# Context loaded in pieces of two chunks by 256 tokens, key weight chunks in between, rounded halves awaited apart

## The chip, the cores and the metric

The kernel runs on one Trainium2 chip with all eight cores. Each core takes one batch element, and the cores exchange nothing. The metric is the device time in microseconds of the slowest core.

## The reference, cut to what matters

Per core, one cross-attention layer and one mixture-of-experts layer, each with a layer norm ahead and a residual around it, all in fp32:

```python
q = layernorm(x) @ Wq + bq; k = ctx @ Wk + bk; v = ctx @ Wv + bv      # 1024 x 512, 16 heads of 32
scores = where(|i - j| <= 128, q @ k.T / sqrt(32), -1e9)
x = x + softmax(scores) @ v @ Wo + bo
sel = sigmoid(layernorm(x) @ expert_sel.T); gates = top4 of 16, normalised
x = x + sum_e gates_e * relu(layernorm(x) @ keys_e) @ values_e        # 16 experts of 128
```

## The kernel before, in words

Every fp32 operand of a matmul is split into a rounded half (fp32r, "hi") and a remainder ("lo"), and every product is three matmuls: hi by hi, lo moving operand by hi weight, hi by lo weight (`PRODUCTS`). ACT makes the hi half with a copy, DVE or POOL the lo half with a subtraction.

The program is one list of steps (`all_steps`), sorted by the times in the table `TIMES`. Each engine walks the list and issues the steps that are its own, so the table sets the order on each engine and nothing else: a step starts when its engine is free and its semaphores are there. The queues are in order.

The start-up is what the change touches. SP issues every load in a fixed order on one queue (L569 context, L560 key weights, L573 tokens, L563 query weights, L566 value weights). The context comes transposed, as eight tiles of 128 tokens with all four 128-row chunks of the model width. The key weights come as four chunks. PE starts with 16 idle products on `k_stage` (L1025), 512 columns each. Then it computes the keys of the first 512 tokens with products of 256 columns (L1016): half 0 (tokens 0 to 255) for chunk 0, 1, 2, 3, then half 1 likewise, each step doing four head groups by three products. That is 96 products. Ahead of chunk 0 of a half PE waits for hi and lo of all its context tiles, and ahead of each chunk of half 0 for the lo half of that weight chunk.

After them PE goes on in a fixed order of jobs: keys of the second 512 tokens for group 0 (L1063, 12 products of 512 columns), transposes of normalised token tiles 0 and 1 (L1053, four products each), keys of group 1, transposes of tiles 2 and 3, keys of groups 2 and 3, queries of groups 0 and 1, and then the attention, in which scores, value projections and transposes of the probabilities alternate. Between tile 3's load and its transpose stand `ln_stats` on DVE (L848 to L850), `ln_rstd` on POOL (L690) and `ln_apply` on DVE (L856). On POOL, `ln_rstd` of tile 3 stands behind the remainder of the first half of the query weights (L682), which needs the rounded half of it from ACT (L740), which needs its load. On DVE, `ln_apply` of tiles 2 and 3 stands behind the second step of the bias and split of the first four key jobs (L861), whose first step is ACT's `round` (L751).

Order of ACT and DVE around the query weights, from the table:

```
ACT   ... round k0, round k1, weight q0, round k2, round k3, round k(0,1), weight q1, round tx0, tx1, ...
DVE   ... evac k0, evac k1, ln_stats 3, evac k2, evac k3, ln_apply 2, ln_apply 3, evac k(0,1), ...
POOL  ... ln_rstd 2, weight_lo q0, ln_rstd 3, weight_lo v0, ...
```

Of the kernel before, what the change touches and what calls it, by code (L numbers as in the profile page):

```python
# [5 lines left out]
ALU = mybir.AluOpType  # L6
# [6 lines left out]
CORES = 8  # L13
P = 128
# [49 lines left out]
WARM = {("first", 0, 0): 16}  # L64
# [5 lines left out]
        "job": (52, 909, 1053, 1197, 1341, 1485, 1629, 1773, 1809, 1845, 1881, 1917, 2009, 2100, 2195, 2238, 2282,  # L70
# [4 lines left out]
        "c_hi": (298, 370, 1012, 1084, 1176, 1248, 1320, 1392),  # L75
        "c_lo": (364, 436, 1078, 1150, 1242, 1314, 1386, 1507),
        "round": (1835, 1892, 2044, 2101, 2212, 2364, 2412, 2577, 2634, 2682, 2948, 3318, 3497, 3766, 6339, 7337,
        7645, 7871, 8115, 8370, 8905, 9681, 11905, 12664),
        "evac": (1967, 2033, 2200, 2266, 2438, 2504, 2564, 2649, 2715, 2775, 3020, 3390, 3570, 4054, 4123, 4571, 5447,
        5761, 6326, 6411, 7409, 7716, 7934, 8177, 8432, 8987, 9756, 10303, 10778, 11173, 12056, 12779),  # L80
        "store": (2045, 2111, 2278, 2344, 2516, 2727, 3098, 3468, 9065, 9834, 12134, 12857),
        "load_weight": (8376, 9881),
        "weight": (620, 760, 850, 940, 1950, 2269, 3223, 3556, 11313, 12024),
        "weight_lo": (686, 826, 916, 1006, 2058, 2835, 3331, 3664, 11918, 12133),
        "load_rest": (3890,),
        "load_tokens": (3796, 3843),
        "ln_stats": (1573, 1674, 1821, 2099, 4470, 5197, 5346, 5869),
        "ln_rstd": (1686, 1787, 1934, 2292, 4763, 5747, 6332, 7152),
        "ln_apply": (1775, 1922, 2332, 2393, 6177, 6675, 6720, 8001),
        "sel_split": (3778,),  # L90
        "score": (3752, 4103, 4511, 4953, 5449, 5894, 6390, 6727, 7093, 7472, 7891, 8397, 8950, 9464, 9881, 10333,
# [5 lines left out]
        "mask": (3828, 3862, 3985, 4019, 4196, 4319, 4367, 4414, 4639, 4687, 4735, 4783, 5046, 5094, 5149, 5298, 5525,  # L97
# [7 lines left out]
        "exp": (3873, 3923, 4030, 4080, 4255, 4378, 4438, 4499, 4698, 4759, 4820, 4881, 5111, 5209, 5506, 5567, 5628,  # L105
# [7 lines left out]
        "invert": (3977, 4278, 4462, 4631, 5016, 5142, 5559, 5638, 6222, 6386, 6394, 6964, 6972, 7354, 7362, 7370,  # L113
# [4 lines left out]
        "norm": (3996, 4042, 4297, 4342, 4482, 4538, 4651, 4707, 5035, 5091, 5161, 5217, 5579, 5635, 5691, 5800, 6242,  # L118
# [154 lines left out]
def build_kernel(nc, x, ctx_in, wq, bq, wk, bk, wv, bv, wo, bo, sel, keys, values, route_scale, out):  # L273
# [14 lines left out]
    with ExitStack() as whole:  # L288
# [267 lines left out]
        with nc.Block() as block:  # L556
            @block.sync
            def _(sp):
# [19 lines left out]
                for t in range(2):  # L578
                    load_c(t)
# [686 lines left out]
```

## Time and profile before

| | us |
|---|---|
| median of three runs | 396.71 (376.28 to 396.78) |
| the profiled execution | 376.66 |
| its span on core 4, the slowest | 374.9 |
| spans of the eight cores | 373.1 to 374.9 |
| PE busy on core 4 | 368.8 (98%) |
| DVE, ACT, POOL busy on core 4 | 279.2, 192.9, 181.3 |

The profiled execution's own time is 1.8 us more than the span of its slowest core. It agrees with the lowest of the three runs within 0.4 us. Start times in the rows count from the start of the span.

### The profile page before, as it was taken

Reading aid. Unit: us, or ns where it says so; the run is one execution under the profiler, and the core shown is the slowest. Engines: PE = TensorE matmul, PEld = TensorE weight load, DVE = VectorE, ACT = ScalarE, POOL = GpSimd, SP = SyncE. Lnnn points to the kernel's source line nnn. Section 1 sums busy time; section 2 is a strip of 40 time slices with the busy share of each in tenths; the row PEclk is TensorE's granted clock in tenths of the full one; section 3 lists DMA queues with packets and bytes.
Section 4 is the critical chain, followed back from the end, with each engine's and each line's share of the span. In section 5 each row is a group of like instructions: output and inputs, shape, how many; then the busy total and the mean of one; then the engine's idle time right before and its main releaser. Section 6 shows DMA issues by size and latency. Waiting matters only on the chain.

```text
span 374.9 us, 7050 instructions; the slowest of 8 cores (373.1 to 374.9 us)
## 1 busy us (share of the span) xinstructions
PE 368.8 (98%) x2235; PEld 294.9 (79%) x2235; DVE 279.2 (74%) x733; ACT 192.9 (51%) x482; POOL 181.3 (48%) x230
## 2 busy tenths in 40 slices
PE   8999999999999999999999999999999999999996
PEld 6978778668787887678887887888878888888884
DVE  2786899988788989977877775386877765566476
ACT  4474656999867966856537643122423233133311
POOL 3242244555446587446466467533335445255421
PEclk9999999999999999999999999999999999999999
DMA  7975700001785592852233123302143342434223
GB/s 211 287 263 214 198 11 3 3 3 71 194 241 128 173 228 74 182 151 56 59 88 110 29 79 148 114 28 84 30 112 74 91 125 79 140 70 125 87 84 112
DMA packets 22676, 42.69 MB, mean 114 GB/s; under 512 B 2800, under 2 KB 5104, under 8 KB 22384
## 3 DMA queue, kind: packets, MB, share of 16 engines
q1 hardware_dynamic: 21776, 40.68, 38.2%
q10 hardware_dynamic: 864, 1.57, 1.1%
q8 instruction: 18, 0.29, 0.3%
q14 instruction: 18, 0.15, 0.1%
HBM read 34.90 MB, written 6.82 MB: 111 GB/s over the span
## 4 chain that ended last, share of the span: by engine, by line
PE 82%; DMA 8%; DVE 2%; SPq 2%; issue 2%; ACT 1%; POOL 1%; DVEq 0%; ACTq 0%; POOLq 0%
PE bank L1196 23%; PE bank L1228 22%; PE bank L1119 10%; PE bank L1063 6%; PE bank L1158 5%; PE bank L1139 5%; PE bank L1073 4%; DMA q_raw<-L_xattn_Wq_dram 3%; PE bank L1105 2%; PE bank L1086 2%; DMA x<-x_dram 2%; DMA x_in<-x_dram 2%; SPq L569 1%; PE bank L1176 1%; PE bank L1168 1%
## 5 line engine op out<-in xcount | busy, mean ns | idle before, releaser
L698 POOL TENSOR_SCALAR probs<-probs,row_inv 128x384 f32<-128x384 f32 (+1 forms) x128 | 71.3, 572 | 67.8 <-DVE row_inv L895 67.8
L992 DVE SCALAR_TENSOR_TENSOR x<-bank,gates,x 128x512 f32<-128x512 f32 x127 | 89.0, 744 | 16.6 <-PE bank L1228 16.0
L767 ACT ACTIVATE probs<-neg_scores,neg_max 128x384 f32<-128x384 f32 (+1 forms) x128 | 74.7, 589 | 10.4 <-DVE neg_max L886 9.4
L886 DVE CUSTOM_DVE_ANT_0 neg_scores<-bank,window 128x384 f32<-128x384 f32 (+1 forms) x128 | 63.0, 517 | 10.4 <-PE bank L1086 7.3
L716 POOL TENSOR_TENSOR values_lo<-raw_expert,values_hi 128x512 fp32r<-128x512 f32 x32 | 41.4, 1293 | 52.3 <-ACT values_hi L805 52.3
L813 ACT ACTIVATE active_hi<-bank 128x512 fp32r<-128x512 f32 x32 | 19.1, 596 | 76.9 <-PE bank L1196 76.5
L716 POOL TENSOR_TENSOR keys_lo<-raw_expert,keys_hi 128x512 fp32r<-128x512 f32 x32 | 41.4, 1293 | 29.3 <-ACT keys_hi L805 29.3
L1119 PE MATMUL bank<-ident,probs 128*128 128x128 f32 x352 | 51.3, 276 | 0.2 <-DVE probs_t L535 0.2
L1196 PE MATMUL bank<-x_t_hi,keys_hi 128*128 128x512 f32 x128 | 50.9, 397 | 0.0
L1228 PE MATMUL bank<-values_hi,active_hi 128*128 128x512 f32 x127 | 50.4, 397 | 0.0
L1196 PE MATMUL bank<-x_t_hi,keys_lo 128*128 128x512 f32 x128 | 50.0, 390 | 0.0
L1196 PE MATMUL bank<-x_t_lo,keys_hi 128*128 128x512 f32 x128 | 49.9, 390 | 0.0
L1228 PE MATMUL bank<-values_hi,active_lo 128*128 128x512 f32 x127 | 49.6, 390 | 0.0
L1228 PE MATMUL bank<-values_lo,active_hi 128*128 128x512 f32 x127 | 49.5, 390 | 0.0
L1119 PEld LDWEIGHTS bank<-ident,probs 128*128 128x128 f32 x352 | 40.6, 141 | 10.4 <-issue 3.6
L970 DVE SCALAR_TENSOR_TENSOR active_lo<-bank,active_hi 128x512 fp32r<-128x512 f32 x32 | 22.0, 689 | 30.0 <-ACT active_hi L813 30.0
L533 ACT COPY probs_t<-bank 128x384 f32<-128x384 f32 (+1 forms) x69 | 30.3, 455 | 20.4 <-PE bank L1119 19.8
L535 DVE COPY probs_t<-bank 128x384 f32<-128x384 f32 (+1 forms) x59 | 29.6, 512 | 7.3 <-PE bank L1119 7.2
L805 ACT CAST values_hi<-raw_expert 128x512 fp32r<-128x512 f32 x32 | 19.8, 619 | 18.8 <-PE bank L1228 18.8
L1196 PEld LDWEIGHTS bank<-x_t_hi,keys_lo 128*128 128x128 f32 x128 | 24.0, 188 | 5.1
L1196 PEld LDWEIGHTS bank<-x_t_hi,keys_hi 128*128 128x128 f32 x128 | 24.1, 188 | 4.9 <-issue 0.4
L1228 PEld LDWEIGHTS bank<-values_hi,active_hi 128*128 128x128 f32 x127 | 23.9, 188 | 5.0 <-issue 0.4
(132 smaller groups left out, 653.5 us busy)
## 6 DMA issues: line engine op xcount, KB each, us to landing
raw_expert<-L_ffn_keys_dram SPq DMA_DIRECT2D x32, 256.0 KB, 2.9
raw_expert<-L_ffn_values_dram SPq DMA_DIRECT2D x32, 256.0 KB, 2.7
stack_k<-k_scratch SPq DMA_DIRECT2D x12, 320.0 KB, 7.8
stack_q<-q_scratch SPq DMA_DIRECT2D x12, 256.0 KB, 4.9
c_raw<-ctx_dram SPq DMA_DIRECT2D x8, 256.0 KB, 7.3
x_in<-x_dram SPq DMA_DIRECT2D x4, 512.0 KB, 8.1
k_scratch<-k_stage SPq DMA_DIRECT2D x4, 512.0 KB, 3.1
q_scratch<-q_stage SPq DMA_DIRECT2D x4, 512.0 KB, 3.6
```

What stands on the lines that cost most here:

```text
L533: eng.copy(dst, src).then_inc(pt_by_act, 1)
L535: eng.tensor_copy(dst, src).then_inc(pt_by_dve, 1)
L698: pool.tensor_scalar(p, p, row_inv[:, u % RING:u % RING + 1], 1.0, ALU.mult, ALU.mult).then_inc(normed, 1)
L716: pool.tensor_tensor(split_w[what][1][:, n % 2, :], raw_expert[number % NRAW][:], split_w[what][0][:, n % 2, :].bitcast(F32), ALU.subtract ...
L767: act.activation(probs[:, u % RING, lo:hi], neg_scores[:, u % NSM, lo:hi], ACT.Exp, bias=neg_max[:, u % RING:u % RING + 1], scale=-1.0, ac ...
L886: dve.tensor_tensor_reduce(out=neg_scores[:, u % NSM, lo:hi], in0=bank[score_ring(u)][:, lo:hi], in1=window[:, lo:hi], scale=-SCALE, scala ...
L970: dve.scalar_tensor_tensor(out=active[1][:, n % 2, :], in0=hidden_bank[:], scalar=0.0, in1=active[0][:, n % 2, :].bitcast(F32), op0=ALU.ma ...
L992: dve.scalar_tensor_tensor(out=x2[blk][:, t, :], in0=bank[value_ring(n * TB + t)][:], scalar=gates[:, blk, t, e:e + 1], in1=x2[blk][:, t, ...
L1063: last = pe.matmul(dst[:], w["q"][a][:, g // 2, c, g % 2 * P:g % 2 * P + P] if q == "q" else w["k"][a][:, c, g * P:g * P + P], x_t[s][:, c ...
L1119: last = pe.transpose(bank[turn_ring(u)][:, col:col + P], probs[:, u % RING, col:col + P], ident[:])
L1196: last = pe.matmul(hidden_bank[:], split_w["keys"][a][:, n % 2, c * P:c * P + P], x2_t[blk][s][:, c, :], start=(c == 0 and m == 0), stop=( ...
L1228: last = pe.matmul(bank[value_ring(number)][:], active[a][:, n % 2, t * P:t * P + P], split_w["values"][v][:, n % 2, :], start=(m == 0), s ...
```

## The change

1. The context is laid out and loaded as eight pieces of two chunks by 256 tokens. Piece n holds tokens 256 * (n // 2) onwards and chunks 2 * (n % 2) and the next one. Each piece is as large as a tile was (128 rows of 2 KB).
2. The loads are issued as piece 0, weight chunks 0 and 1, piece 1, weight chunks 2 and 3, pieces 2 and 3, and then as before. Before it was tiles 0 and 1, weight chunks 0 to 3, tiles 2 and 3.
3. In each of the first steps PE waits for the rounded context piece and the rounded weight chunk, does the hi by hi products of the four groups, waits for the context remainder, does four products, waits for the weight remainder (half 0), and does the last four. Before, the three products of one group followed each other.
4. The idle products are 9 ahead of the first step and 3 ahead of the second, instead of 16 ahead of the first.
5. `TIMES` is written anew for the whole kernel. The jobs of PE keep their order up to the first scores. ACT now has round k2 ahead of weight q0, and weight q1 ahead of round k3 and round k(0,1); weight v1 ahead of round k(3,1). DVE has the remainder of weight chunk 0 ahead of that of context piece 0, and the remainder of context piece 2 ahead of that of weight chunk 3. Behind the first scores neighbouring steps swap places on every engine, by at most 26 places. The set of steps is the same. Some entries, in units of 0.01 us:

| step | before | after |
|---|---|---|
| first, half 0, chunk 1 | 909 | 666 |
| keys of the second 512 tokens, group 0 | 1917 | 1776 |
| transposes of tile 3 | 2603 | 2461 |
| weight q0 on ACT | 1950 | 1865 |
| queries of group 0 | 3196 | 3054 |
| last addition | 36913 | 36762 |

```diff
-WARM = {("first", 0, 0): 16}
+WARM = {("first", 0, 0): 9, ("first", 0, 1): 3}
...
-        c_t = [at(106 + 16 * n, f"c_t_{part}", [P, NT, C, P], F32R) for n, part in enumerate(("hi", "lo"))]
-        c_raw = at(122, "c_raw", [P, NT, C, P])
+        c_t = [at(106 + 16 * n, f"c_t_{part}", [P, NT // 2, 2, 2, 2 * P], F32R) for n, part in enumerate(("hi", "lo"))]
+        c_raw = at(122, "c_raw", [P, NT // 2, 2, 2, 2 * P])
...
-                for t in range(2):
-                    load_c(t)
-                for c in range(C):
-                    load_k_piece(c)
-                for t in range(2, TB):
-                    load_c(t)
+                load_c(0)
+                load_k_piece(0)
+                load_k_piece(1)
+                load_c(1)
+                load_k_piece(2)
+                load_k_piece(3)
+                for n in range(2, TB):
+                    load_c(n)
...
                     if kind == "first":
                         half, c = args
-                        if c == 0:
-                            wait_context(pe, (2 * half, 2 * half + 1))
-                        if half == 0:
-                            wait_weight_lo(pe, weight_number("k", c))
-                        for g in range(GROUPS):
-                            last = first_products(g, half, c)
+                        pe.wait_ge(c_hi, 2 * half + c // 2 + 1)
+                        pe.wait_ge(weight_hi, weight_number("k", c) + 1)
+                        for m in range(3):
+                            if m == 1:
+                                wait_context_lo(pe, 2 * half + c // 2)
+                            elif m == 2 and half == 0:
+                                wait_weight_lo(pe, weight_number("k", c))
+                            for g in range(GROUPS):
+                                last = first_product(g, half, c, m)
```

## Rows read from the trace of the kernel before

**Rows 1.** The cores: span and mean granted clock of TensorE.
```profile
core 0: 373.5 us, clock 1.000
...
core 4: 374.9 us, clock 1.000
```

**Rows 2.** The page, busy time of each engine, core 4.
```profile
PE 368.8 (98%) x2235; PEld 294.9 (79%) x2235; DVE 279.2 (74%) x733; ACT 192.9 (51%) x482; POOL 181.3 (48%) x230
```

**Rows 3.** Timeline of the start, core 4: start, duration, engine, instruction, idle before.
```profile
3.48 0.62 ACT L727 CAST c_t_hi<-c_raw 128x512 fp32r<-128x512 f32 x1 [1.48 <-DMA c_raw<-ctx_dram]
4.50 0.62 ACT L727 CAST c_t_hi<-c_raw 128x512 fp32r<-128x512 f32 x1 [0.39 <-DMA c_raw<-ctx_dram]
5.19 1.27 POOL L420 TENSOR_TENSOR c_t_lo<-c_raw,c_t_hi 128x512 fp32r<-128x512 f32 x1 [2.23 <-ACT c_t_hi L727]
6.74 0.62 ACT L740 CAST wk_hi<-k_raw 128x512 fp32r<-128x512 f32 x1 [1.63 <-DMA k_raw<-L_xattn_Wk_dram]
7.40 0.69 DVE L832 TENSOR_TENSOR wk_lo<-k_raw,wk_hi 128x512 fp32r<-128x512 f32 x1 [2.57 <-ACT wk_hi L740]
8.09 0.62 ACT L740 CAST wk_hi<-k_raw 128x512 fp32r<-128x512 f32 x1 [0.72 <-DMA k_raw<-L_xattn_Wk_dram]
8.23 0.36 PE L1016 MATMUL bank<-c_t_hi,wk_hi 128*128 128x256 f32 x1 [0.24 <-DVE wk_lo L832]
8.91 1.29 ACT L740 CAST wk_hi<-k_raw 128x512 fp32r<-128x512 f32 x2 [0.20 <-DMA k_raw<-L_xattn_Wk_dram]
```

**Rows 4.** Idle products, core 4, then cores 5 and 3: stretch, its length, PE busy (starts).
```profile
1.43:5.70 4.27, 4.26 (x10) 3.40 (x11) 1.00 0.77 170
7.14:7.99 0.85, 0.85 (x4) 0.38 (x2) 1.00 1.03 364
...
1.43:4.56 3.13, 3.12 (x7) 2.48 (x8) 1.00 0.72 214
...
1.43:7.12 5.69, 5.68 (x13) 4.47 (x14) 1.00 0.85 201
```

**Rows 5.** The first half of the 96 first products (L1016), core 4.
```profile
8.20:14.00 5.80, 5.76 (x48) 5.80 (x49) 1.00 1.00 323
```

**Rows 6.** Chain of waits, 20 to 34 us, core 4: start, length, what ended last.
```profile
9.46 12.79 DMA q_raw<-L_xattn_Wq_dram
22.28 1.06 ACT wq_hi L740
23.40 2.42 POOL wq_lo L682
25.82 0.70 POOL ln_rs L690
26.54 0.56 DVE x_in L856
```

**Rows 7.** PE timeline, transposes of tokens, core 4.
```profile
26.25 0.63 PE L1053 MATMUL bank<-ident,x_in 128*128 128x128 f32 x4
27.23 0.63 PE L1053 MATMUL bank<-ident,x_in 128*128 128x128 f32 x4 [0.36 <-DVE x_in L856]
```

**Rows 8.** Timeline of core 0: DVE from the landing of the tokens, and PE's transposes of tiles 2 and 3.
```profile
17.44 0.69 DVE L848 BATCH_NORM_STATS2 ln_st<-x_in 128x6 f32<-128x512 f32 x1 [1.83 <-DMA x_in<-x_dram]
...
25.02 1.00 DVE L856 TENSOR_SCALAR x_in<-x_in,ln_mv,ln_rs 128x512 f32<-128x512 f32 x2
...
26.34 1.03 PE L1053 MATMUL bank<-ident,x_in 128*128 128x128 f32 x8
```

**Rows 9.** ACT timeline of core 4, around the query weights.
```profile
22.28 1.05 ACT L740 CAST wq_hi<-q_raw 128x1024 fp32r<-128x1024 f32 x1 [2.01 <-DMA q_raw<-L_xattn_Wq_dram]
```

**Rows 10.** Core 4: second step of keys 2 and 3, first scores and values.
```profile
23.95 1.41 DVE L861 SCALAR_TENSOR_TENSOR kq<-bank,bias_k,kq 128x512 fp32r<-128x512 f32 x2 [1.20 <-ACT kq L751]
38.95 0.62 PE L1105 MATMUL bank<-kq 32*128 32x256 f32 x12
39.50 0.50 PE L1073 MATMUL bank<-wv_hi,c_t_hi 128*128 128x512 f32 x1
```

More of the change, by code:

```diff
@@ new lines @@
+        "c_hi": (298, 710, 947, 1019, 1111, 1183, 1255, 1327),
+        "c_lo": (497, 776, 1013, 1140, 1205, 1249, 1321, 1468),
+        "round": (1694, 1751, 1808, 2055, 2112, 2169, 2216, 2435, 2493, 2540, 2860, 3271, 3356, 3624, 6197, 7195,
+        7504, 7729, 7973, 8228, 8763, 9498, 11780, 12511),
+        "evac": (1927, 1993, 2059, 2226, 2384, 2450, 2510, 2569, 2635, 2695, 2932, 3344, 3428, 3843, 4154, 4874, 5136,
+        5783, 6184, 6269, 7273, 7566, 7792, 8035, 8290, 8845, 9696, 10236, 10624, 11020, 11876, 12626),
@@ new lines @@
+        "store": (2005, 2071, 2137, 2304, 2462, 2647, 3010, 3422, 8923, 9774, 11954, 12704),
+        "load_weight": (9495, 9821),
+        "weight": (370, 620, 800, 875, 1865, 1960, 3081, 3176, 11027, 11838),
+        "weight_lo": (436, 686, 866, 1079, 1989, 2755, 3189, 3495, 11762, 11947),
+        "load_rest": (3720,),
+        "load_tokens": (3626, 3673),
+        "ln_stats": (1533, 1634, 1781, 2125, 4289, 4391, 5293, 5605),
+        "ln_rstd": (1646, 1747, 1894, 2238, 4567, 5328, 5624, 6004),
@@ new lines @@
+        26677, 27373, 28112, 28579, 29194, 29742, 30289, 30838, 31383, 31862, 32409, 32956, 33572, 34121, 34666,
+        35216, 35692, 36240),
+        "value": (16415, 16551, 16620, 16980, 17048, 17231, 17436, 17504, 17917, 18089, 18157, 18294, 18431, 18499,
[8 rows of a table added]
+        "add": (16510, 16816, 16882, 17079, 17200, 17325, 17777, 17843, 18012, 18184, 18252, 18389, 18566, 18632,
[8 rows of a table added]
+        "final": (29180, 32942, 35233, 35280, 36642, 36708, 36774, 36805),
+        "res_bias": (12681, 12807, 13145, 14139, 22324, 23072, 23198, 23324),
@@ L215 @@
+        "out_evac": (13094, 13471, 13960, 14488, 23534, 24218, 24765, 25416),
[6 rows of a table added]
+        "logits": (15194, 27249),
+        "logits_evac": (15621, 27452),
+        "logits_turn": (15736, 27571),
+        "logits_sum": (15784, 27619),
+        "router_exp": (15840, 27652),
+        "route": (15810, 16114, 16298, 27644, 27932, 28640),
 }
@@ L410, in raw_of, with piece, context_of, wait_context_lo @@
             return raw_rows[:, half].rearrange("p (c n) -> p c n", c=RAW_HALF)
-        def wait_context(eng, tiles):
-            by_dve = sum(t in CTX_BY_DVE for t in range(max(tiles) + 1))
-            eng.wait_ge(c_lo_dve, by_dve)
-            eng.wait_ge(c_lo_pool, max(tiles) + 1 - by_dve)
-        def split_context(eng, t):
-            eng.wait_ge(c_hi, t + 1)
-            return eng.tensor_tensor(c_t[1][:, t], c_raw[:, t], c_t[0][:, t].bitcast(F32), ALU.subtract)
+        def piece(whole, n):
+            return whole[:, n // 2, n % 2]
+        def context_of(part, c, t):
+            return c_t[part][:, t // 2, c // 2, c % 2, t % 2 * P:t % 2 * P + P]
+        def wait_context_lo(eng, last):
+            by_dve = sum(n in CTX_BY_DVE for n in range(last + 1))
+            eng.wait_ge(c_lo_dve, by_dve)
+            if last + 1 > by_dve:
+                eng.wait_ge(c_lo_pool, last + 1 - by_dve)
+        def split_context(eng, n):
+            eng.wait_ge(c_hi, n + 1)
+            return eng.tensor_tensor(piece(c_t[1], n), piece(c_raw, n), piece(c_t[0], n).bitcast(F32), ALU.subtract)
         def weight_number(name, half):
@@ L1010, in in_part, with first_product @@
                     return list(enumerate(products))[part * share:(part + 1) * share]
-                def first_products(g, half, c):
-                    tokens = slice(half * 2 * P, half * 2 * P + 2 * P)
-                    for m, (a, s) in enumerate(PRODUCTS):
-                        last = pe.matmul(job_bank(("k", g, 0))[:, tokens], w["k"][a][:, c, g * P:g * P + P],
-                                         c_t[s][:, 2 * half:2 * half + 2, c], start=(c == 0 and m == 0),
-                                         stop=(c == C - 1 and m == 2), skip_group_check=True)
-                    return last
+                def first_product(g, half, c, m):
+                    a, s = PRODUCTS[m]
+                    return pe.matmul(job_bank(("k", g, 0))[:, half * 2 * P:half * 2 * P + 2 * P],
+                                     w["k"][a][:, c, g * P:g * P + P], c_t[s][:, half, c // 2, c % 2],
+                                     start=(c == 0 and m == 0), stop=(c == C - 1 and m == 2), skip_group_check=True)
                 pe.wait_ge(warm_ready, 1)
@@ L1027, in _ @@
                         half, c = args
-                        if c == 0:
-                            wait_context(pe, (2 * half, 2 * half + 1))
-                        if half == 0:
-                            wait_weight_lo(pe, weight_number("k", c))
-                        for g in range(GROUPS):
-                            last = first_products(g, half, c)
+                        pe.wait_ge(c_hi, 2 * half + c // 2 + 1)
[7 more added lines that the diff above has]
+                                last = first_product(g, half, c, m)
                     elif kind == "job" and args[0] == "k" and args[2] == 0:
-                        first_products(args[1], 1, C - 1).then_inc(job_full, 1)
+                        for m in range(3):
+                            last = first_product(args[1], 1, C - 1, m)
+                        last.then_inc(job_full, 1)
                     elif kind in ("job", "begin"):
@@ L1058, in _ @@
                             elif g == 0 and not part:
-                                wait_context(pe, range(TB, NT))
+                                wait_context_lo(pe, NT - 1)
                             if q == "q" and g % 2 == 0 and half == 0 and not part:
```

95 lines of the change are left out of this document (34 added, 61 removed), and 188 rows, old and new, of the table TIMES.

## The prediction

> **What bounds the kernel now.** I read the cores first [rows 1]: all at full clock, core 4 the slowest with 374.9 us, core 0 with 373.5. The page gives PE 98% busy on core 4 [rows 2], so a microsecond that PE loses early and does not get back is a microsecond at the end. That is visible between cores: core 4 begins the transposes of token tile 3 at 27.23 us, core 0 does those of tiles 2 and 3 in one block from 26.34 [rows 7, 8], and core 4 ends 1.4 us later than core 0 [rows 1]. So the question is not how early PE begins, but where it is after its last early wait.
>
> Then the start. PE has two waits in it. One is the wait for the first weight remainder, up to 8.23 us [rows 3], partly covered by the idle products, which end at 7.99 [rows 4]. The other is at tile 3's transposes, with 0.36 us of idle time before 27.23 [rows 7], of which the engine's record hides a part. The chain of waits says what the second one hangs on [rows 6]: the load of the first half of the query weights lands at 22.26 after 12.8 us in the queue, ACT rounds it, POOL makes its remainder (2.42 us), and only then does POOL get to the row scale of tile 3, and DVE to applying it. Between the two waits PE runs without a break: 96 products of 256 columns, half of which take 5.8 us, 0.12 us each [rows 5].
>
> **The start of PE, step by step, core 4.** The order of loads changes, but not their number, sizes or queue, so I take landings by place in the queue. Second place landed just before 4.50, third before 6.74, fourth before 8.09, fifth before 8.91 [rows 3]. The idle products run at 0.427 us each while the clock is at 1.2 GHz (10 in 4.27) and about 0.23 at 2.4 GHz [rows 4]. Nine of them end at 1.44 + 9 * 0.427 = 5.28.
> - Step 0: weight chunk 0 is now in second place, rounded by 5.12. PE does four hi by hi products at the low clock, 256 columns at half of 0.427, 0.213 each: to 6.13. DVE now makes the weight remainder first, then that of context piece 0: 2 * 0.69 from 5.15, to 6.55. PE goes on at about 6.7 with eight products, the first three still slow, the clock rising at about 7.15 as before, and is done at about 7.95. Three idle products at 0.23 make it 8.65, by when the third place has long been rounded (7.36).
> - Step 1 needs weight chunk 1 (third place): no wait, 12 products of 0.12; to about 10.1.
> - Step 2 needs piece 1 and chunk 2 (fourth and fifth place): chunk 2 is rounded at 9.53. The remainder of piece 1 is POOL's, 1.27 us from 8.75 [rows 3]: 10.05. No wait; to about 11.55.
> - Step 3: its weight remainder now stands behind that of context piece 2 on DVE: about 12.4, so the last four products wait 0.1 us or a little more and it ends at about 13.0. Then 48 products of 0.12: 18.8.
>
> Before it was 19.8. So PE reaches the second 512 tokens 1.0 us earlier. The table of times counts on 1.4 there, and on 1.5 at the end of the kernel. Waits added on PE cost it at most an instruction in its queue per wait; they lie inside this sum and the slack below.
>
> The least known term is the second place. If a weight load is slow whatever its place, chunk 0 lands at 6.7 [rows 3] and the gain at 18.8 shrinks to about 0.5; if it lands with the first piece, at 3.5, nothing comes sooner, as the nine idle products last until 5.28. Both ends are hidden by what follows.
>
> **What then ends last.** PE is ready for tile 2's transposes at 25.2 and for tile 3's at about 25.7. Tile 3 is not: the query weights are in the same place of the same queue behind the same bytes, so they land at 22.26. ACT is free then, before and after (2.01 us idle ahead of it [rows 9]). POOL's order is unchanged, so its remainder, scale and DVE's apply end as before, at 27.1. PE resumes at 27.23, and the 1.0 us is idle time ahead of it: 0.36 becomes about 1.4. The change in ACT's order does not help either: weight q1 now stands ahead of round k3, so evac k3 ends at about 25.8 instead of 25.4 [rows 10], and apply of tile 2 to 26.3, which is later than PE's 25.2 but sooner than 27.1. Step on the path: 0.0 us.
>
> The other cores differ only in which landing it is. On core 0 the query weights are early, but tokens land at 17.4, and from there DVE has work in one piece until apply 2 and 3 are done at 26.0 [rows 8]: four statistics, four applies and four evacuations stand in that queue before and after. PE's transposes at 26.34 are 0.3 us behind it, and the new order puts round k3 behind the second weight half. I get 0.0 to 0.4 us there. The slowest core decides, and that is the one whose loads are late: 0.0 to 0.3.
>
> Behind that: weight v1 is rounded about 1.2 us sooner, ahead of round k(3,1), and so its remainder is about 0.3 us sooner. PE went from the first scores to the value products at 39.50 without an idle time between them [rows 10], so nothing of this is on the path. The swaps in the attention are worked out for a PE 1.4 us earlier than it will be, but everything behind it moves with PE, so I put them at nothing. No row shows what they do; the bound is the spread between cores that run one and the same program, 1.4 us [rows 1], either way. I take the middle, as they make no new work.
>
> Sum: 376.66 of the profiled execution minus 0.3 gives 376.4 us. Its span would be 374.6. The median of the runs shown, 396.71, is 20 us above that execution; the lowest of them, 376.28, stands with it, and it is those two that I forecast against.
>
> **A rule on the clock.** The same 16 idle products meet the rise after 7 of them on core 5 (4.57 us) and after 13 on core 3 (7.1) [rows 4]. In this trace the number of products does not fix the rise. The Trainium skill, TensorE: Matmul & The Clock Gate, part 1, has it that warming up takes time and not a number of matmuls, and in its closing table that TensorE should be busy continuously to get there. The second half speaks against this change, which puts a hole of 0.6 us between its first products. By the rows alone the sum stays 376.4; if the holes put off the rise, it is the second rival.
>
> **The rivals.**
> - The gain survives. For it: PE is busy 98%, and on core 0 PE did not wait at tile 2. Against it: rows 6. It would need the query weights or the scale of tile 3 a microsecond sooner. Then the slowest core gains 1.0 to 1.4: 375.4 us.
> - The clock rises late, and the kernel is slower. Place: the first 48 products, where PE has a hole at 6.1 and one in step 3. A product at the low clock costs 0.093 us more. The slack ahead of tile 3 is 27.23 - 25.7, about 1.5 us, so up to 16 more slow products cost nothing, which is the point from which it decides. If the clock rose only behind half 0, step 3 would end at about 16.2 (48 * 0.213 from 5.28, and 0.7 of waits), the first products at 22.0 instead of 18.8, and after the slack 1.7 us remain: 378.3 us. For it: the rises scatter by 3 us. Against it: the holes are short beside what is busy.
> - The new order behind the first scores costs or gives something of its own, within 1.4 us: 375.2 to 377.8. For it: DVE, ACT and POOL are busy 74, 51 and 48% over the kernel and hand work to each other there. Against it: planned differences keep constant over the whole table.
> - The change does not load as it says would need other bytes or sizes per piece; both are equal, so I give this no part.
>
> **How the numbers follow.** Forecast 0.58, gain survives 0.17, late clock 0.10, order alone 0.15 (half each way). The time is the likeliest case's, 376.4. The range 375.0 to 377.7 holds the forecast's own range (375.9 to 376.8), the surviving gain and most of the third rival, and leaves out the late clock and the edges. Over 2% would be 7.5 us, about what a measurement of this kernel can tell from no change. No case reaches it; a clock that stays low well into the keys would (12 more 512-column products at 0.2 us each are 2.4 us), and I give that 0.02. Faster by so much 0.01, within 2% 0.97.
>
> **What would show it.** First product of L1016's successor at about 5.3 us instead of 8.2; second 512 tokens at about 18.8; an idle time of 1 to 1.5 us on PE ahead of the transposes of tiles 2 and 3, released by DVE's apply; the query weights landing at 20 to 22.5 us as before; queries of group 0 at the same time as before on core 4. It is wrong if the query weights land earlier, if products keep the 0.21 us spacing behind 9 us, or if PE passes tile 3 before 26.5 on the slowest core.

## The result, and the profile after

The changed kernel takes 379.8 us (median of 19 runs, 377.15 to 381.91), the kernel before on the same chip 376.81 us (median of 19, 376.28 to 396.93). In some executions of either kernel the cores of one die or of both run at a lower clock and take up to 20 us more; ratios leave these out. The ratio is 1.0068, 95% interval 1.0048 to 1.0087: slower by 0.7%. The forecast was 376.4 us, in a range of 375.0 to 377.7, a little faster than before. The time lies above the range and moved the other way. It stayed within 2%, which the prediction gave 0.97.

The cores of the changed kernel, to be laid beside [rows 1]: span and mean granted clock.

```profile
core 0: 375.4 us, clock 1.000
...
core 4: 376.3 us, clock 1.000
```

The clock is full in this execution, as before. Core 0 went from 373.5 to 375.4, core 4 from 374.9 to 376.3, so the loss lies inside the program. PE's own work has not grown: busy 366.9 us of 376.3 on core 4, against 368.8 [rows 2], DVE 279.7, ACT 194.0, POOL 181.2. Something makes PE wait. The view of PE's waits on core 4 lists them (what was waited for: us in total, times, longest):

```profile
PE bank L1133 <- ACT probs_t L542: 2.0, 1, 2.0
PE bank L1067 <- DVE kq L872: 1.6, 1, 1.6
PE bank L1034 <- DVE k_stage L837: 1.4, 1, 1.4
PE bank L1026 <- DVE wk_lo L843: 0.4, 1, 0.4
PE bank L1026 <- DVE c_t_lo L429: 0.2, 1, 0.2
```

The same view of the kernel before:

```profile
PE bank L1025 <- DVE k_stage L826: 1.4, 1, 1.4
PE bank L1053 <- DVE x_in L856: 0.4, 1, 0.4
PE bank L1016 <- DVE wk_lo L832: 0.2, 1, 0.2
...
```

The 1.4 us are the wait ahead of the idle products, in both. New are 1.6 us at the token transposes (0.4 before), which eat what the start gained, and 2.0 us at a transpose of probabilities, which nothing pays for.

**The start.** PE and DVE on core 4, in the columns of [rows 3]:

```profile
4.17 0.62 ACT L751 CAST wk_hi<-k_raw 128x512 fp32r<-128x512 f32 x1 [0.27 <-DMA k_raw<-L_xattn_Wk_dram]
...
4.82 0.69 DVE L843 TENSOR_TENSOR wk_lo<-k_raw,wk_hi 128x512 fp32r<-128x512 f32 x1 [3.43 <-ACT wk_hi L751]
...
5.32 0.63 PE L1026 MATMUL bank<-c_t_hi,wk_hi 128*128 128x256 f32 x4
...
6.17 0.74 PE L1026 MATMUL bank<-c_t_lo,wk_hi 128*128 128x256 f32 x4 [0.21 <-DVE c_t_lo L429]
...
12.30 0.74 PE L1026 MATMUL bank<-c_t_hi,wk_lo 128*128 128x256 f32 x4 [0.38 <-DVE wk_lo L843]
```

Weight chunk 0, now second in the queue, is there at 4.17, and the first product is at 5.32 instead of 8.23. The second 512 tokens begin at 18.63 instead of 19.82. The products from 5.32 on start 0.12 us apart, the spacing of 2.4 GHz. On this core the spacing had turned fast during the ninth idle product, and the idle time of 0.21 ahead of 6.17 did not bring the slow one back. Over the eight cores the spacing turns fast at 4.5 to 7.1 us; before it was 4.6 to 7.6. (The column of the granted clock reads 1.00 in this stretch at either spacing, as in [rows 4], so the level is read from the spacing here.)

**The token transposes.** DVE and PE of core 4 from the landing of the tokens, to be laid beside [rows 7, 8, 10]:

```profile
18.43 0.69 DVE L859 BATCH_NORM_STATS2 ln_st<-x_in 128x6 f32<-128x512 f32 x1 [1.23 <-DMA x_in<-x_dram]
...
21.91 0.54 DVE L867 TENSOR_SCALAR x_in<-x_in,ln_mv,ln_rs 128x512 f32<-128x512 f32 x1
...
22.36 2.06 DVE L872 SCALAR_TENSOR_TENSOR kq<-bank,bias_k,kq 128x512 fp32r<-128x512 f32 x3
...
23.16 1.31 PE L1067 MATMUL bank<-ident,x_in 128*128 128x128 f32 x8 [1.63 <-DVE kq L872]
...
27.09 1.04 PE L1067 MATMUL bank<-ident,x_in 128*128 128x128 f32 x8
```

The tokens land at 18.4 in this execution (16.4 in the one of before). From there DVE does three statistics and two applies, and only then the first evacuation of keys (22.36), whose bank the transpose of tile 0 needs. PE stands 1.63 us there, passes tiles 2 and 3 without a wait, and starts the queries of group 0 at 33.45. Before it was 33.42. Over the eight cores the start gave 1.0 us (19.66 to 18.70 for the second 512 tokens, mean of eight). The mean start of the queries is 32.75 us against 32.72, so all of it was gone 14 us later.

**The loss.** From the first scores on core 4 runs about 0.25 us ahead of before (transposes of the fifth token tile at 77.14 against 77.40). It is still ahead at 135 us. From 140 us on it is about 1.4 us behind, to the end. ACT and PE there, timeline of core 4:

```profile
136.78 1.23 ACT L816 CAST keys_hi<-raw_expert 128x512 fp32r<-128x512 f32 x2 [1.95 <-DMA raw_expert<-L_ffn_keys_dram]
138.98 0.62 ACT L816 CAST values_hi<-raw_expert 128x512 fp32r<-128x512 f32 x1 [0.96 <-DMA raw_expert<-L_ffn_values_dram]
139.50 0.47 ACT L542 COPY probs_t<-bank 128x384 f32<-128x384 f32 x1
...
140.03 0.44 PE L1133 MATMUL bank<-ident,probs 128*128 128x128 f32 x2 [2.00 <-ACT probs_t L542]
```

The chain of waits follows it back (start, length, what ended last):

```profile
129.90 0.37 SPq L632
...
130.83 0.83 SPq L665
...
131.70 7.20 DMA raw_expert<-L_ffn_values_dram
...
138.98 0.04 ACT values_hi L816
...
139.50 0.48 ACT probs_t L542
...
140.03 0.44 PE bank L1133 x2
```

The new table puts the roundings of the first three expert weights one behind the other ahead of a copy of transposed probabilities. The three loads are issued on SP behind the store of a query piece (L632), at 130.32 to 131.70, and take 6 to 7 us to land. ACT stands in that block, and the copy that frees PE's bank stands behind it. SP and ACT of the kernel before:

```profile
113.39 0.36 SPq L654 DMA_DIRECT2D raw_expert<-L_ffn_keys_dram  x1
...
130.61 0.79 SPq L654 DMA_DIRECT2D raw_expert<-L_ffn_keys_dram  x1
131.45 0.52 SPq L657 DMA_DIRECT2D raw_expert<-L_ffn_values_dram  x1
...
137.16 0.61 ACT L805 CAST keys_hi<-raw_expert 128x512 fp32r<-128x512 f32 x1
...
145.44 0.62 ACT L805 CAST keys_hi<-raw_expert 128x512 fp32r<-128x512 f32 x1
...
148.13 0.62 ACT L805 CAST values_hi<-raw_expert 128x512 fp32r<-128x512 f32 x1
```

There the first load went out 17 us sooner; the second and third were no earlier than after the change, but ACT came to them only at 145 and 148 us and waited for none. What was moved is mostly the roundings: the second and third stand 9 and 13 instructions further ahead on ACT and run 8 and 9 us sooner, under loads that could not follow them.

The same reading on all eight cores, worked out from the traces: from the start of group 0's queries to the end the kernel before takes 341.11 us in the mean, the changed one 342.06. The 0.95 us are PE's wait for `probs_t`: 1.6, 1.4, 2.0, 0.3, 0.9 and 1.2 us on cores 0, 2, 4, 5, 6 and 7, 0.93 in the mean of eight. The kernel's time is the slowest core's, and the wait scatters with the landings.

The profiled execution took 1.5 us more than before (378.13 against 376.66), the median of the runs 3.0. The clocks of the runs say where the rest lies. In 6 of the 19 runs every core has a mean granted clock of 0.998 or more, and they took 377.15 to 378.13 us; the profiled execution is one of them. In the other 13 the slowest core has 0.990 to 0.996, and they took 378.17 to 381.91 us. None of these 13 left a trace, but run e2 below did, with such cores in it.

### The profile page after: what moved, and what is told of

It reads as the page before. It is cut to its first block, busy times and chain, and to the rows that moved or that the text cites. A ratio compares the mean times of both kernels' runs of the same rounds, so it can differ in the third digit from the quotient of the medians.

```text
span 376.3 us, 7053 instructions; the slowest of 8 cores (372.9 to 376.3 us)
## 1 busy us (share of the span) xinstructions
PE 366.9 (98%) x2231; PEld 293.5 (78%) x2231; DVE 279.7 (74%) x733; ACT 194.0 (52%) x482; POOL 181.2 (48%) x230
## 4 chain that ended last, share of the span: by engine, by line
PE 88%; DMA 5%; DVE 3%; SPq 2%; issue 2%; ACT 0%; DVEq 0%; ACTq 0%
PE bank L1210 23%; PE bank L1242 22%; PE bank L1133 10%; PE bank L1077 8%; PE bank L1087 6%; PE bank L1153 5%; PE bank L1172 4%; PE bank L1119 3%; DMA x_in<-x_dram 3%; PE bank L1100 2%; DMA raw_expert<-L_ffn_values_dram 2%; SPq L578 1%; PE bank L1067 1%; PE bank L1190 1%; PE bank L1182 1%
## 5 line engine op out<-in xcount | busy, mean ns | idle before, releaser
L981 DVE SCALAR_TENSOR_TENSOR active_lo<-bank,active_hi 128x512 fp32r<-128x512 f32 x32 | 22.0, 688 | 31.6 <-ACT active_hi L824 31.6
L1242 PEld LDWEIGHTS bank<-values_hi,active_lo 128*128 128x128 f32 x127 | 23.8, 188 | 5.1
```

The costliest lines, as they stand in the source:

```text
L1242: last = pe.matmul(bank[value_ring(number)][:], active[a][:, n % 2, t * P:t * P + P], split_w["values"][v][:, n % 2, :], start=(m == 0), s ...
```

## The experiments

Two columns serve for all of them: A is the mean start of group 0's queries over eight cores (what the start gave), B the mean time from there to the end (what the order behind it gave). Both are worked out from each kernel's trace, one execution each. Between two executions of one kernel A moved by up to 0.7 (e3, e3c) and B by up to 0.5 (e4, e4b).

| kernel | ratio to before, 95% | A us | B us |
|---|---|---|---|
| before | 1 | 32.72 | 341.11 |
| changed | 1.0068 (1.0048 to 1.0087) | 32.75 | 342.06 |
| e1 new start, old order | 0.9987 (0.9959 to 1.0015) | 32.69 | 341.04 |
| e2 old start, new order | 1.0129 (1.0077 to 1.0181) | 32.75 | 343.27 |
| e3 four entries back | 0.9986 (0.9963 to 1.0009) | 32.49 | 340.85 |
| e3c the same again | 1.0005 (0.9978 to 1.0033) | 33.20 | 341.27 |
| e5 three roundings back | 0.9999 (0.9977 to 1.0022) | 32.90 | 341.08 |
| e4 the load back | none | 33.40 | 341.00 |
| e4b the same again | 1.0035 (1.0012 to 1.0058) | 33.12 | 341.51 |
| e8 no idle products | 0.9995 (0.9970 to 1.0021) | 33.25 | 341.19 |
| e6 start's queues reordered | 1.0030 (1.0006 to 1.0054) | 34.87 | 340.74 |
| e7 and tokens loaded sooner | 1.0034 (0.9995 to 1.0072) | 34.46 | 340.66 |
| e9b e6 without the collision | 0.9986 (0.9959 to 1.0013) | 32.63 | 340.71 |
| e9c the same again | 0.9991 (0.9974 to 1.0008) | 32.72 | 340.92 |
| e10b e9 and tokens loaded sooner | 1.0016 (0.9998 to 1.0034) | 33.14 | 340.69 |

The seven executions with the new start and its queues as changed (changed, e1, e3, e3c, e4, e4b, e5) have a mean A of 32.9, the two with the old start (before, e2) 32.7. So nothing of the 1.0 us is left at the queries.

**1. Which half is it.** The changed kernel's code and its entries up to the end of the first 96 products, with the table of before behind them; and the reverse.

```diff
# e1, against the changed kernel: every entry but first products, context and k weights
-        "raw": (12751, 12798, 12845, ...
+        "raw": (11173, 12904, 12951, ...
-        "split": (13190, 13241, 13292, ...
+        "split": (13553, 14319, 14590, ...
# e2, against the kernel before: the new entries behind the first products
-        "split": (13553, 14319, 14590, ...
+        "split": (13190, 13241, 13292, ...
```

> The changed start alone (piece layout, load order, the waits apart, 9 and 3 idle products, and the new table entries of the first steps), with the table of before for all other steps. Theory A (the later order costs: the loads and roundings of the first expert weights): no stall of 2 us on PE near 138 us, and the time is that of before or a little less, 375.8 to 376.9 us. Theory B (the start itself costs, by tokens that land later and idle PE ahead of tile 0): as slow as the changed kernel, 378 us or more, with PE 1 us later at the first scores than before. Theory C (both give nothing, the loss is the sum of many swaps in the attention): as theory A in time.

> The kernel before with its old start, and the new table for all steps behind it. Theory A: it has the whole loss, 1.3 to 2.5 us over before (378.1 to 379.3), with a stall of about 2 us of PE near 138 us behind ACT's wait for the expert weights. Theory B: time of before, 376.3 to 377.0. Theory C: it has the loss too, but spread over 40 to 230 us.

Measured: e1 376.77 us, ratio 0.9987; e2 380.03 to 383.48 us in the runs of its ratio, 1.0129. The new order alone costs more than the change as a whole, the new start alone costs nothing and gives nothing that the ratio can tell. In e2 PE waits for `probs_t` on every core, 0.9 to 3.6 us. Core 6, waits of PE and timeline of ACT:

```profile
PE bank L1131 <- ACT probs_t L545: 3.6, 1, 3.6
```

```profile
134.98 1.21 ACT L817 CAST keys_hi<-raw_expert 128x512 fp32r<-128x512 f32 x2 [0.64 <-DMA raw_expert<-L_ffn_keys_dram]
140.12 0.62 ACT L817 CAST values_hi<-raw_expert 128x512 fp32r<-128x512 f32 x1 [3.93 <-DMA raw_expert<-L_ffn_values_dram]
140.65 0.47 ACT L545 COPY probs_t<-bank 128x384 f32<-128x384 f32 x1
```

The keys were there by 135, the values came at 140.1: it is the third load on which this core's block ended.

On three cores the clock joins in. PE waits 2.3, 3.6 and 2.0 us on cores 0, 6 and 7, and in or behind the wait the granted clock falls to 0.50 for about 3 us. Core 6, in the columns of [rows 4]:

```profile
136.90:140.60 3.70, 0.64 (x5) 1.00 0.94 179
140.60:144.00 3.40, 2.83 (x10) 0.50 1.07 219
144.00:148.00 4.00, 4.00 (x32) 1.00 0.70 153
```

From the queries of group 0 to the end these cores take 3.6, 4.8 and 3.4 us more than the mean of before, which is 1.2 to 1.4 us more than the wait itself. The other five waited 0.9 to 1.6 us, stayed at 1.00, and lost no more than they waited. On these cores the wait cost twice: its own time, and a stretch at half the clock behind it. The wait of 2.00 us on core 4 of the changed kernel was not followed by such a stretch; where the limit lies is not shown. In all 5 of e2's runs in the ratio the slowest core has a mean granted clock below 0.997, as in 13 of 19 of the changed kernel; in e1, e3 and e5, whose traces have no such wait, it is so in 8 of 35. That the low clocks of the changed kernel's runs stand behind this wait is an inference from these counts.

**2. Which entries.** Four entries of the changed table go back to about their old places.

```diff
# e3, against the changed kernel
-        "raw": (12751, 12798, ...
+        "raw": (11000, 12798, ...
-        "split": (13190, 13241, 13292, 15939, ...
+        "split": (13400, 14216, 14262, 15939, ...
```

> The changed kernel with four table entries altered: the load of the first expert keys goes back ahead of the store of queries (2,1), and the roundings of the first three expert weights go back between the moves and exponentials where they stood before. Theory A: the stall at 138 us goes and the time falls by 1.3 us or more below the changed kernel's 379.8, to 376 to 377.5. Theory C: it gains 0.5 us or less, to 379 or more. Theory B: no gain.

Measured 376.81 us, ratio 0.9986; PE has no wait of 0.2 us or more on any core between 60 and 235 us, and B is 340.85. Putting back these four numbers out of some 1,800 takes away the whole loss.

**3. The load or the roundings.** e5 takes back only the three roundings, e4 only the first load.

> The changed kernel with the roundings of the first three expert weights back in their places on ACT; the load of the first expert keys stays late, behind the store of queries (3,1). Theory A with ACT's place as the cause: nearly the whole of the gain of the run with both, 376.5 to 378. If instead the late load is the cause, ACT still waits for it one step later: gain of 0.5 us or less, 379 or more.

> The changed kernel with only the load of the first expert keys back ahead of the store of queries (2,1); ACT's three roundings stay in one block ahead of the moves. If ACT's block is what costs: ACT still waits there, now for the second keys and the values, and the time stays near the changed kernel's, 378.5 to 380. If the late load alone costs: 376.5 to 377.5.

> e4 again: only the load of the first expert's keys is back at its old place, the three roundings still follow each other on ACT ahead of the move. Theory A (the block of roundings waits for the loads, and the second and third load are late by themselves): the block still ends late, part of the loss stays, ratio 1.002 to 1.005. Rival B (the one load behind the store of the queries is all of it): ratio 0.998 to 1.001.

Measured: e5 377.2 us, ratio 0.9999. e4 gave 378.06 and 378.31 us, too few runs for a ratio. In its trace PE waits for `probs_t` on two cores only, 0.9 and 0.3 us, and B is 341.00, as before the change; its slowest core was late at the start. Once more (e4b) it gave 378.93 us, ratio 1.0035, with waits of 0.6 to 1.4 us on five cores and none on three. With the load alone back ACT still waits, and longest for the third load. Core 4 of e4b:

```profile
134.45 0.60 ACT L828 CAST keys_hi<-raw_expert 128x512 fp32r<-128x512 f32 x1
135.59 0.62 ACT L828 CAST keys_hi<-raw_expert 128x512 fp32r<-128x512 f32 x1 [0.54 <-DMA raw_expert<-L_ffn_keys_dram]
138.09 0.62 ACT L828 CAST values_hi<-raw_expert 128x512 fp32r<-128x512 f32 x1 [1.87 <-DMA raw_expert<-L_ffn_values_dram]
138.61 0.47 ACT L554 COPY probs_t<-bank 128x384 f32<-128x384 f32 x1
...
139.14 0.44 PE L1145 MATMUL bank<-ident,probs 128*128 128x128 f32 x2 [1.40 <-ACT probs_t L554]
```

So the loss needs the block of roundings: without it the late load costs nothing (e5). With the block and the load back in its place a part of the loss is left, 1.0035. How much of the rest the late load adds is not settled, as the intervals overlap (1.0012 to 1.0058, and 1.0048 to 1.0087 for the changed kernel) and the two executions with the load back differ by 0.5 in B.

**4. Is the clock in it at the start.** e3 without any idle product. PE is idle up to its first product, at 4.9 to 5.7 us.

```diff
-WARM = {("first", 0, 0): 9, ("first", 0, 1): 3}
+WARM = {}
```

> The changed kernel with roundings and load back, and no idle products at all, so that PE begins with the first products near 5.2 us at the low clock. My second rival (a late rise of the clock costs the start): the rise comes later than 8 us and the first 96 products end at 20 us or later; since about 1.5 us are slack there the whole kernel loses 0 to 1.5 us, 376.8 to 378.3. Without that effect: 376.8 as with idle products.

Measured 377.55 us, ratio 0.9995 (e3: 0.9986). The products run at the low clock much longer. PE of core 4:

```profile
5.47 1.20 PE L1038 MATMUL bank<-c_t_hi,wk_hi 128*128 128x256 f32 x4 [5.47 <-ACT wk_hi L763]
...
10.28 1.05 PE L1038 MATMUL bank<-c_t_hi,wk_lo 128*128 128x256 f32 x4
...
12.29 0.64 PE L1038 MATMUL bank<-c_t_hi,wk_lo 128*128 128x256 f32 x4
```

Four products take 0.85 us up to 11.1 and 0.48 from 11.8 on; on the other cores the spacing turns at 8.4 to 11.3. Even so PE is at the second 512 tokens only 0.6 us later than in e3 (mean 19.45 against 18.84), and e3c, the same kernel as e3, has 19.24 there. A is 33.25, beside 32.49 and 33.20. Neither A nor the time shows the late rise, so a loss of this size at the start falls into the slack, as the second rival's price had it.

**5. Can the start's gain be kept.** PE waits at the transposes for chains over ACT, POOL and DVE. e6 is e3 with the scale of tile 3 ahead of POOL's remainder of the query weights, the rounding of those weights later, and the first evacuation of keys ahead of the token statistics.

```diff
-        "evac": (1927, ...
+        "evac": (1780, ...
-        "weight": (370, 620, 800, 875, 1865, 1960, ...
+        "weight": (370, 620, 800, 875, 2114, 2218, ...
-        "weight_lo": (436, 686, 866, 1079, 1989, ...
+        "weight_lo": (436, 686, 866, 1079, 2240, ...
-        "ln_rstd": (1646, 1747, 1894, 2238, ...
+        "ln_rstd": (1646, 1747, 1894, 1985, ...
```

> The changed kernel with the roundings and the load back (as in the run that had both, 376.8), and the queues of the start reordered: the row scale of tile 3 ahead of the remainder of the query weights on POOL, the rounding of the query weights behind that of keys 3 and of the second tokens' keys on ACT, the evacuation of keys 0 ahead of the statistics of tile 2 on DVE. Theory D (the start's gain is lost behind the query weights): 0.5 to 1.0 us less, 375.8 to 376.3. Theory E (it is lost because DVE has 8.6 us of work in one chain behind the landing of the tokens): unchanged within 0.3 us, the wait only moves from the transposes of tile 0 to those of tile 2.

Measured 379.1 us, ratio 1.0030, and A is 34.87: about 2 us lost at the start, where both theories had none. Core 2, DVE, POOL and then PE:

```profile
23.78 2.68 DVE L879 TENSOR_SCALAR x_in<-x_in,ln_mv,ln_rs 128x512 f32<-128x512 f32 x1
23.80 2.37 POOL L705 TENSOR_TENSOR wq_lo<-q_raw,wq_hi 128x1024 fp32r<-128x1024 f32 x1
...
26.61 1.08 PE L1079 MATMUL bank<-ident,x_in 128*128 128x128 f32 x8 [1.32 <-DVE x_in L879]
```

The apply of tile 2 takes 2.7 us instead of 0.54, on all eight cores. In this order POOL's subtraction and DVE's apply start within 0.02 us of each other.

e7 adds to e6 that token tiles 0 and 1 are loaded ahead of context pieces 4 to 7, and their statistics made sooner.

```diff
+                load_x(0)
                 for n in range(TB, NT):
                     load_c(n)
-                for pair in range(2):
-                    load_x(pair)
+                load_x(1)
...
-        "ln_stats": (1533, 1634, ...
+        "ln_stats": (1319, 1320, ...
-        "ln_rstd": (1646, 1747, ...
+        "ln_rstd": (1330, 1471, ...
-        "ln_apply": (1735, 1882, ...
+        "ln_apply": (1470, 1735, ...
```

> As the run before it, and the load of the first token pair goes ahead of context pieces 4 to 7, with the statistics of tiles 0 and 1 ahead of the last two context remainders on DVE. Theory E: PE passes the transposes of tokens without a wait on most cores, about 1 us earlier, and the time falls to 375.3 to 376.0. Theory D alone: no more than the run before. A theory F, that the context then comes late and PE waits ahead of the second 512 tokens: no gain or a loss, 376.5 to 377.5.

Measured: ratio 1.0034. The tokens come sooner on some cores (first statistics at 14.5 to 18.3), but then the context is late, PE reaches the second 512 tokens at 18.7 to 21.7, and the collision is still there. No core's queries begin sooner than at 32.9.

e9 holds POOL until the fourth apply is done, and so takes the collision out of e6; e10 does the same to e7.

```diff
+                        if (name, half) == ("q", 0):
+                            pool.wait_ge(xn_ready, nth("ln_apply", TB - 1))
```

> As the run with the start's queues reordered, and POOL starts the remainder of the query weights only when DVE has applied the scale to tile 3. There it began in the same instant as the apply of tile 2, and that took 2.7 us instead of 0.54. Theory G (a large POOL subtraction holds up DVE's apply): each apply takes 0.54 us again, PE passes the transposes of tile 2 about 2 us earlier than in that run, and the time falls from 379.1 by 1.5 to 2.5 us, to about 377 or less on a like chip. Without G: no change. Beside it theory D still says 0.5 to 1 us below the kernel with roundings and load back only, theory E the same as that kernel within 0.3 us.

> As the run with the first token pair ahead of context pieces 4 to 7, with the same wait on POOL. Theory E: cores without late context pass tile 3 about 1.4 us earlier than in that run (25.5 instead of 26.9), and the kernel is 0.5 to 1.2 us faster than with roundings and load back only. Theory F: the cores whose context lands at 18 us or later decide, and there is no gain over that kernel.

> The changed kernel with the load of the first expert keys and the three roundings back in place, again, on the same chip as the two runs above: ratio to before as the first time, 0.996 to 1.001.

> The changed kernel unaltered on the same chip. Theory A: 1.3 us or more above the run with roundings and load back, ratio to before 1.004 to 1.009.

These four have times and no ratios: 390.65, 389.63, 390.51 and 391.06 us, beside 391.07 for the kernel before on that chip. What they expected of the time stays open. The traces of e9 and e10 show that every apply takes about 0.54 us again. Hence once more, on other chips:

> e9_reordered_without_collision again, on another chip: the start's queues reordered, POOL's remainder of the query weights held until the tokens' layer norm is applied, late loads and roundings where the kernel before has them. Theory C (the early gain of PE is kept to the end once PE no longer waits at the token transposes): the slowest core reaches the last transpose of tokens 0.7 to 1.0 us sooner than in the kernel before, and the ratio is 0.9975 to 0.9985. Rival D (the time given back behind the first scores eats it): PE is sooner at the transposes but the same or later at the first value products of the attention, and the ratio is 0.999 to 1.001.

> e10_tokens_ahead_without_collision again, on another chip: as e9 with the loads of token tiles 0 and 1 ahead of context pieces 4 to 7. Theory C: as for e9, ratio 0.9975 to 0.9985. Theory F (context of the second 512 tokens comes too late on some cores, and PE waits up to 1.5 us for it before those keys): ratio 0.999 to 1.003.

> e3 again: the changed kernel with the load of the first expert's keys and the roundings of the first three expert weights at the places of the kernel before, beside e9 and e10 on the same chip. Both theories: ratio 0.997 to 1.001, as e3 gave 0.9986. What e9 gains beside it is what the waits at the token transposes are worth.

> The reordered start without the collision a third time, on another chip, because its interval (0.9959 to 1.0013) still holds no change. Theory C (what PE gains at the start is kept to the end): ratio 0.9965 to 0.999. Rival D (nothing of it arrives): 0.999 to 1.001.

Core 2 of e9b, where POOL now starts behind the applies:

```profile
26.00 0.99 DVE L881 TENSOR_SCALAR x_in<-x_in,ln_mv,ln_rs 128x512 f32<-128x512 f32 x2
...
27.15 2.39 POOL L707 TENSOR_TENSOR wq_lo<-q_raw,wq_hi 128x1024 fp32r<-128x1024 f32 x1 [1.09 <-DVE x_in L881]
```

A falls from 34.87 (e6) to 32.63 and 32.72, the ratio from 1.0030 to 0.9986 and 0.9991. So the collision was what e6 lost. But A is no better than before the change. On four cores of e9b (1, 3, 5, 6), where the first statistics start at 16.6 to 17.4, PE passes all transposes without a wait and the queries begin at 31.6 to 32.4. On the other four they start at 18.2 to 18.4, PE waits 1.5 us at tile 1, and the queries begin at 33.2 to 33.5, the place where before and the changed kernel have them on core 4. e10b loads the tokens first and moves the cost to the context: cores 0, 2, 4 and 6 have their queries at 31.5 to 31.8, core 3 at 33.1, cores 1, 5 and 7 at 34.3 to 35.7. In both traces the slowest cores have their first 30 us set by what lands last.

No version beats the kernel before by more than the runs can tell. The ratios of e9b and e9c, 0.9986 and 0.9991, have intervals that reach into both what theory C and what rival D expected, so the time does not decide between these; A does not show the 0.7 to 1.0 us of theory C. e9 and e3 are ahead of the changed kernel by 0.6 to 0.8%, going by their ratios.

## Why the prediction was wrong

- *Landings by place in the queue*: held within 0.6 us. Chunk 0 was rounded from 4.17 on (forecast: there by 4.50), chunk 1 at 6.61 (6.74), piece 1 at 7.52 (8.09), chunk 2 at 8.33 (8.91).
- *The start of PE*: first product 5.32 (forecast 5.28), second step at 7.93 (8.65), wait in step 3 of 0.38 us (0.1 "or a little more"), second 512 tokens at 18.63 (18.8). Step 0 was shorter because the first four products ran 0.12 apart, not 0.21: the clock had risen by then on this core. The 5.28 is luck. The first idle product takes 0.59 us, not 0.427, so nine slow ones end at 5.45, as on cores 1, 2 and 6; core 4 was at 5.32 because its ninth was already faster. In step 3 the sum has the weight remainder ready at 12.4 and PE there at 12.5, which is no wait, where it states one of 0.1.
- *The gain is lost ahead of the transposes, and the queries begin as before*: held in its sum, 33.45 for 33.42 on core 4. Its place was wrong. I had tile 3 wait for the chain of the query weights [rows 6]. Core 4 waited at tile 0, for the chain of DVE behind the tokens. Tile 3 would have made it wait as long: DVE had work in one piece up to the applies of tiles 2 and 3, which it did at 26.01 to 27.0, and PE reached them at 27.09. The prediction names that chain for core 0 [rows 8] and treats it as the other cores' matter. Five cores (0, 2, 4, 6, 7) waited that way for `kq`, 0.3 to 1.6 us. Three (1, 3, 5) waited for `x_in` at tile 2, 0.2 to 0.7 us, and not behind POOL's remainder either, but behind the second half of the query weights, which the new order rounds ahead of round k3. The chain of core 1, up to DVE's evacuation of keys 3:

```profile
10.34 12.43 DMA q_raw<-L_xattn_Wq_dram
...
22.79 1.05 ACT wq_hi L751
23.84 0.59 ACT kq L762
```

The prediction saw this swap and had it end ahead of tile 3's chain. So the chain of [rows 6] ended last on none of the eight. Which one does goes by the landings of the execution, and one trace gives one draw of these. That the queries began as before on core 4 is in this sense a right number from another mechanism.
- *"The swaps in the attention ... I put them at nothing", bound 1.4 us*: **this is the step that failed.** A term was put at nothing because "everything behind it moves with PE". It cost 0.95 us in the mean of the cores and 1.4 on core 4 in the profiled execution, 3.0 us in the median of the runs, and 1.3% with the old start in e2; with the three roundings back it is gone (e5, 0.9999). Nothing in the program "moves with PE" where a load on another queue does not: SP's loads are tied to the store of the queries, and two of the roundings on ACT were moved 8 and 9 us ahead, from behind the landing to before it. The table before and the rows of SP and ACT around 130 to 148 us were there to be read. The bound was no bound either. It was the spread between cores that all run the same order, which says nothing of what another order costs; e2's core 6 alone waited 3.6 us. (Over all eight cores that spread was 1.8 us, 373.1 to 374.9; the 1.4 is that of the two cores in [rows 1].)
- *The argument against the third rival*, "planned differences keep constant over the whole table", leaned on the planner's times for PE. Those say nothing of a load that lands when it can.
- *The second rival* (the clock rises late): not seen, and its price fits e8. The fast spacing came at 4.5 to 7.1 us. On cores 0, 3, 4, 5 and 7 that was ahead of the first product, and gaps of 0.5 to 0.8 us between two starts behind it left the spacing fast; on cores 1, 2 and 6 it turned fast among the first products, where no gap between two starts was over 0.45 us. The clause of the Trainium skill that TensorE should be busy continuously (TensorE: Matmul & The Clock Gate, closing table) was therefore hardly put to the test by the start; e8, where PE did nothing before 4.9 us, had the rise at 8.4 to 11.6. What the prediction has nowhere is the clock in the middle of the kernel, where a long wait was followed by a stretch at 0.50 on three cores of e2.
- *The surviving gain*: not seen. e9b shows PE passing the transposes without a wait on four cores, and the other four, whose tokens land 1 to 2 us later, waiting 1.5 us; so the slowest core gained nothing.

## What to carry to other kernels

When a whole schedule is written anew, compare for each load its issue, its landing and the first instruction that waits for it on an in-order engine, and name what stands behind that instruction; a copy of 0.5 us behind three roundings cost 3.0 us in the median here, and the start gave nothing that reached the end. A bound taken from the spread between cores running one order does not hold for another order. Look at the granted clock behind a long wait of PE as well as at the wait. And a gain at the start is worth what the latest landing leaves of it: look at all cores and more than one execution before naming the one chain that ends last.

## What the runs showed of the hardware

DVE's apply (a tensor with two column operands, 128x512 fp32, input and output in SBUF) takes 0.54 us alone and 2.7 us when POOL starts a subtraction of two SBUF tensors (2.37 us) in the same instant; it ends 0.3 us after POOL's does (26.46 and 26.17 us on core 2 of e6). In the kernel before the apply at 25.27 took 0.83 us, to 26.10, again 0.3 us after POOL's subtraction, which ended at 25.82 [rows 6]. DVE's own subtraction of two SBUF tensors is held as well: `c_t_lo` takes 0.69 us on DVE alone and up to 1.24 beside POOL's, on the cores of the kernel before. DVE's operations with an input in PSUM are not: evacuations with a bias (0.74) and the masks of the scores (0.55) have the same duration beside POOL as alone. The Trainium skill, SBUF — State Buffer, section "SBUF: two separate sides", names these classes: the port pair that DVE and GpSimd share is held for a whole instruction, and the other side blocks. The trace agrees, by the 2.7 against 0.54 us. The section gives the pair to the one that starts first; by the records DVE's apply began 0.02 us ahead of POOL's subtraction on all eight cores of e6, and DVE was the one held. I laid out e6 without asking which of the two engines would hold the other.

The stretch at a granted clock of 0.50 behind a wait of 2.0 to 3.6 us is shown on cores 0, 6 and 7 of e2 (140.0 to 143.4, 140.6 to 144 and 139.3 to 142.4 us). Products of 512 columns start 0.43 us apart in it and 0.23 outside.

The second surprise is the landing of the expert weights: of three loads of one size issued within 1.4 us on core 4 of the changed kernel, the third landed 7.2 us behind its issue. Over the eight cores that was 4.9 to 7.2 us, and 8.9 on core 6 of e2, while the context piece at the head of the empty queue landed 2.5 us behind its issue. What else of the 16 engines' traffic lies in between was not measured apart.
